# Parts of keys and queries stored once, two buffers of parts, and the last projection among the first heads' scores

**Profiler page.** How to read it: one execution, slowest core, us unless ns; L and a number is a source line. 1 busy time by engine, 2 the same in 40 slices (tenths; PEclk the granted TensorE clock), 3 DMA queues, 4 the chain that set the end, 5 groups by cost and what they waited for, 6 DMA issues and landing times.

```text
span 176.8 us, 2874 instructions; the slowest of 8 cores (167.5 to 176.8 us)
## 1 busy us (share of the span) xinstructions
PE 154.0 (87%) x1042; PEld 113.2 (64%) x1042; DVE 105.9 (60%) x254; ACT 75.0 (42%) x120; POOL 68.2 (39%) x109
## 2 busy tenths in 40 slices
PE   7659999399996858978999998399899999999993
PEld 2148888286554635534555665284799999999981
DVE  2649612345998899996569777346673444551123
ACT  2057440330362527629336747111683463642210
POOL 1491050000242554366677999602073153510000
PEclk9965999879999687997599999789999999999999
DMA  6899999999996997997303032500037336000003
GB/s 157 223 305 186 154 227 264 171 296 303 187 321 142 165 345 169 192 329 312 85 35 119 5 119 66 174 1 0 4 119 223 133 124 226 11 4 0 0 0 119
DMA packets 15405, 26.58 MB, mean 150 GB/s; under 512 B 2619, under 2 KB 10331, under 8 KB 15003
## 3 DMA queue, kind: packets, MB, share of 16 engines
q1 hardware_dynamic: 10608, 22.62, 46.5%
q0 software_dynamic: 1840, 1.13, 5.8%
q10 hardware_dynamic: 2944, 2.66, 5.0%
HBM read 21.99 MB, written 5.24 MB: 154 GB/s over the span
## 4 chain that ended last, share of the span: by engine, by line
PE 47%; DMA 26%; POOL 11%; DVE 6%; ACT 4%; SPq 2%; issue 2%; ACTq 1%; DVEq 0%
PE bank L718 20%; DMA stack_k<-k_part 12%; PE st_ps L718 10%; DMA w_raw<-weights 10%; POOL pt L411 5%; PE st_ps L735 4%; DMA stack_q<-q_part 4%; POOL w_lo L303 4%; PE bank L735 3%; PE bank L796 3%; DVE bank L604 3%; PE bank L838 2%; PE st_ps L823 2%; DVE k_rest L589 2%; POOL x L426 1%
## 5 line engine op out<-in xcount | busy, mean ns | idle before, releaser
L303 POOL TENSOR_TENSOR w_lo<-w_raw,w_hi 128x1024 fp32r<-128x1024 f32 x14 | 34.2, 2441 | 30.2 <-ACT w_hi L438 30.2
L604 DVE CUSTOM_DVE_ANT_0 bank<-bank,mask_qk_sb 128x512 f32<-128x512 f32 x64 | 34.3, 577 | 9.1 <-PE bank L796 8.7
L477 ACT ACTIVATE pt<-st_ps 128x640 f32<-128x640 f32 x32 | 22.2, 704 | 16.5 <-PE st_ps L823 15.9
L438 ACT CAST w_hi<-w_raw 128x1024 fp32r<-128x1024 f32 x22 | 23.0, 1047 | 7.9 <-DMA w_raw<-weights 7.4
L411 POOL TENSOR_SCALAR_AFFINE_SELECT pt<-pt 128x128 f32<-128x128 f32 x64 | 18.9, 323 | 14.4 <-ACT pt L477 14.2
L796 PE MATMUL bank<-k_st,q_st 97*128 97x512 bf16 x64 | 19.3, 372 | 3.6 <-DVE mx L604 3.0
L303 DVE TENSOR_TENSOR w_lo<-w_raw,w_hi 128x1024 fp32r<-128x1024 f32 x11 | 14.5, 1327 | 9.4 <-ACT w_hi L438 9.4
L823 PEld LDWEIGHTS st_ps<-q_st,k_st 113*128 113x128 bf16 x128 | 12.3, 107 | 9.5 <-issue 4.2
L718 PE MATMUL st_ps<-xT,w_hi 128*128 128x256 f32 x96 | 18.2, 284 | 0.0
L823 PE MATMUL st_ps<-q_st,k_st 113*128 113x256 bf16 (+3 forms) x128 | 15.8, 253 | 1.8 <-ACT pt L477 1.8
L718 PEld LDWEIGHTS st_ps<-xT,w_hi 128*128 128x128 f32 x96 | 15.3, 192 | 0.3
(11 more groups left out here) (109 smaller groups left out, 264.4 us busy)
## 6 DMA issues: line engine op xcount, KB each, us to landing
w_raw<-weights SPq DMA_DIRECT2D x25, 512.0 KB, 5.9
stack_k<-k_part ACTq DMA_DIRECT2D x4, 384.0 KB, 10.2
k_st<-stack_k SPq DMA_DIRECT2D x4, 384.0 KB, 5.4
q_st<-stack_q SPq DMA_DIRECT2D x4, 384.0 KB, 7.7
pt<-x SPq DMA_DIRECT2D x4, 256.0 KB, 4.5
stack_k<-k_part ACTq DMA_DIRECT2D x4, 256.0 KB, 9.6
k_st<-stack_k SPq DMA_DIRECT2D x4, 256.0 KB, 5.2
stack_q<-q_part SPq DMA_DIRECT2D x4, 192.0 KB, 6.7
```

The costliest lines, as they stand in the source:

```text
L303: eng.tensor_tensor(w_lo[:, n % SLOTS, :], w_raw[:, n % RAW, :], w_hi[:, n % SLOTS, :].bitcast(F32), ALU.subtract).then_inc(done, 1)
L438: act.copy(w_hi[:, n % SLOTS, :], w_raw[:, n % RAW, :]).then_inc(w_hi_done, 1)
L477: act.activation(pt_h[h % PT_RING], st_ps[h % 2][:, 0:ST_W], ACT.Exp, scale=1.0 / HD).then_inc(exp_done, 1)
L604: dve.tensor_tensor_reduce(out, out, mask_qk[:, S - n:S], 1.0, NEG, ALU.add, ALU.max, mx[:, h % 4, t:t + 1]).then_inc(maxed, 1)
```

**Old kernel.**

- median of 3 runs: 177.96 us (177.23 to 179.67)
- the profiled execution: 178.6 us; span 176.8 us (core 5, the slowest)
- spans of the cores: 167.5 to 176.8 us
- busy, share of the span: PE 87%, PEld 64%, DVE 60%, ACT 42%, POOL 39%
- DMA: 26.58 MB, mean 150 GB/s; HBM read 21.99 MB, written 5.24 MB
- chain that ended last: PE 47%, DMA 26%, POOL 11%, DVE 6%, ACT 4%
- the DMA in the chain: `stack_k<-k_part` 12%, `w_raw<-weights` 10%, `stack_q<-q_part` 4%
- `stack_k<-k_part`, issue to landing: 10.2 us for 384 KB, 9.6 us for 256 KB
- `k_st<-stack_k`, issue to landing: 5.4 us for 384 KB

**Computes.**

```python
def attn(h):                                   # B=4, S=512, H=32, D=16
    q, k, v = jnp.split(h @ w_attn + b_attn, 3, axis=-1)     # each to (B, S, H, D)
    scores = jnp.einsum('bqhd,bkhd->bhqk', q, k) / 16
    scores = jnp.where(causal, scores + slopes[:, None, None] * rel[None], -inf)
    out = jnp.einsum('bhqk,bkhd->bqhd', softmax(scores), v).reshape(B, S, 512)
    return out @ w_proj + b_proj
def ffn(h):
    return (silu(h @ w_gate.T) * (h @ w_up.T)) @ w_down.T
x = x + attn(layernorm(x))
x = x + ffn(layernorm(x))
```

**Change tried.** The three parts of a group are stored once each, and the loads read a part once for each of the rows that it fills. There are two buffers of parts, the second in memory used later (`x1`, `inverse`, `attn`). The stores of a group are issued ahead of the weight chunks and of the loads of the group before. The last of the four projections is cut into four pieces of six matmuls that stand between the scores of heads 0 to 3, and the values are projected, six matmuls each, between those of heads 4 to 11.

```diff
-    stack_q = nc.dram_tensor("stack_q", [G, TERMS, P, OWN], BF16, kind="Internal").ap()
-    stack_k = nc.dram_tensor("stack_k", [G, TERMS, P, S], BF16, kind="Internal").ap()
+    stack_q = nc.dram_tensor("stack_q", [G, 3, P, OWN], BF16, kind="Internal").ap()
+    stack_k = nc.dram_tensor("stack_k", [G, 3, P, S], BF16, kind="Internal").ap()
...
-        q_part = sb("q_part", [P, 3, OWN], BF16)
+        quotients = sb("quotients", [P, 2 * OWN])
+        inverse, attn = quotients[:, 0:OWN], quotients[:, OWN:2 * OWN]
+        x1 = sb("x1", [P, QT, D])
+        q_part = [sb("q_part", [P, 3, OWN], BF16)[:, :, :],
+                  quotients[:, 0:3 * OWN // 2].bitcast(BF16).rearrange("p (i s) -> p i s", i=3)]
-        k_part = sb("k_part", [P, 3, S], BF16)
+        k_part = [sb("k_part", [P, 3, S], BF16)[:, :, :],
+                  x1[:, :, :].rearrange("p t d -> p (t d)")[:, 0:3 * S // 2].bitcast(BF16).rearrange("p (i s) -> p i s", i=3)]
...
         def store_keys(eng, g, i):
-            r, m = K_ROWS[i]
-            eng.dma_start(stack_k[g, r:r + m].rearrange("r p s -> p r s"),
-                          k_part[:, i:i + 1, :].broadcast_to([P, m, S])).then_inc(k_stored[i], 16)
+            eng.dma_start(stack_k[g, i], k_part[g % 2][:, i, :]).then_inc(k_stored[g % 2][i], 16)
...
+            def store(g):
                 third_parts_made(sp, g, 0)
                 store_keys(sp, g, 2)
                 third_parts_made(sp, g, 1)
+                sp.dma_start(stack_q[g].rearrange("r p s -> p r s"), q_part[g % 2]).then_inc(q_stored[g % 2], 16)
+
+            def stack(g):
+                heads = slice(g * HG, (g + 1) * HG)
+                for i, (r, m) in enumerate(K_ROWS):
+                    sp.wait_ge(k_stored[g % 2][i], (g // 2 + 1) * 16)
+                    sp.dma_start(k_st[r * HD:(r + m) * HD, heads, :],
+                                 stack_k[g, i:i + 1].rearrange("a (e h) s -> a e (h s)", h=HG).broadcast_to([m, HD, HG * S])
+                                 ).then_inc(stacked[g], 16)
+                sp.wait_ge(q_stored[g % 2], (g // 2 + 1) * 16)
                 for r, m in K_ROWS:
-                    sp.dma_start(stack_q[g, r:r + m].rearrange("r p s -> p r s"), q_part[:, 0:m, :]).then_inc(q_stored, 16)
-                for i in range(len(K_ROWS)):
-                    load_keys(i)
-                sp.wait_ge(q_stored, (g + 1) * 48)
-                sp.dma_start(q_st[0:ROW_X, heads, :],
-                             stack_q[g].rearrange("r (e h) s -> (r e) h s", h=HG)).then_inc(stacked[g], 16)
+                    sp.dma_start(q_st[r * HD:(r + m) * HD, heads, :],
+                                 stack_q[g, 0:m].rearrange("r (e h) s -> (r e) h s", h=HG)).then_inc(stacked[g], 16)
...
             sp.dma_start(mask_qk[:, :], mqk_d).then_inc(mask_in, 16)
+            store(0)
             load_chunk(4)
             load_chunk(5)
             stack(0)
+            store(1)
             load_chunk(6)
             stack(1)
+            store(2)
             load_chunk(7)
             stack(2)
+            store(3)
             load_chunk(8)
             stack(3)
...
             low(3)
             third_parts(2)
+            third_parts(3)
             low(6)
-            third_parts(3)
...
-                    if g and c == 0:
-                        for s in k_stored:
-                            act.wait_ge(s, g * 16)
-                    if g and c == 1:
-                        act.wait_ge(q_stored, g * 48)
+                    if g >= 2:
+                        for s in (k_stored[g % 2], q_stored[g % 2:g % 2 + 1])[c]:
+                            act.wait_ge(s, g // 2 * 16)
...
             parts(0)
             high(3)
+            parts(1)
             high(4)
-            parts(1)
             high(5)
             parts(2)
+            parts(3)
...
             copy_values(0)
+            act.wait_ge(rows_in, 32)
+            place_maxima(0)
+            copy_values(1)
             high(6)
-            copy_values(1)
-            act.wait_ge(rows_in, 64)
-            place_maxima(0)
-            parts(3)
...
             rests(0)
+            rests(1)
             low(4)
-            rests(1)
             low(5)
+            rests(2)
             dve.wait_ge(mask_in, 16)
             for h in range(4 * AHEAD):
                 maxima(h)
                 if h in (2, 4):
-                    rests(2, (h // 2 - 1,))
-                if h in (8, 10):
-                    rests(3, (h // 2 - 4,))
+                    rests(3, (h // 2 - 1,))
...
-                    pe.wait_ge(rows_in, 64)
+                    pe.wait_ge(rows_in, 32)
                 if t == 1 and h % HG == 0:
-                    pe.wait_ge(stacked[h // HG], 64)
+                    pe.wait_ge(stacked[h // HG], 96)
...
-            for g in range(G):
+            for g in range(G - 1):
                 project(g)
-            pe.wait_ge(small_in, 32)
             scores(0, 1)
             for h in range(4 * AHEAD):
                 scores(h, 0)
                 scores(h + 1, 1)
-                values(h // AHEAD, h % AHEAD * 4, h % AHEAD * 4 + 4)
+                if h < 4:
+                    project(G - 1, range(6 * h, 6 * h + 6))
+                else:
+                    values(h // 2 - 2, h % 2 * 6, h % 2 * 6 + 6)
```

More of the change, by code:

```diff
@@ L160, in kernel_body @@
         pv_lo = sb("pv_lo", [P, PV_RING, OWN], F32R)
-        inverse = sb("inverse", [P, OWN])
-        attn = sb("attn", [P, OWN])
-        x1 = sb("x1", [P, QT, D])
         x_in = [sem(f"x_in{t}") for t in range(TT)]
@@ L171, in kernel_body @@
         rows_in = sem("rows_in")
+        steps_in = sem("steps_in")
         small_in = sem("small_in")
@@ L193, in kernel_body @@
         part3_pool = sem("part3_pool")
-        q_stored = sem("q_stored")
-        k_stored = [sem(f"k_stored{i}") for i in range(3)]
+        q_stored = [sem(f"q_stored{u}") for u in range(2)]
+        k_stored = [[sem(f"k_stored{u}_{i}") for i in range(3)] for u in range(2)]
         stacked = [sem(f"stacked{g}") for g in range(G)]
@@ L244, in third_parts_made, with third_part @@
                 eng.wait_ge(part3_pool, 2 * (g - THIRD_BY_DVE) + c + 1)
-        def third_part(eng, c, done):
-            part, rest = ((k_part, k_rest), (q_part, q_rest))[c]
+        def third_part(eng, g, c, done):
+            part, rest = ((k_part[g % 2], k_rest), (q_part[g % 2], q_rest))[c]
             eng.tensor_tensor(part[:, 2, :], rest[:, :], part[:, 1, :], ALU.subtract).then_inc(done, 1)
         def store_keys(eng, g, i):
-            r, m = K_ROWS[i]
-            eng.dma_start(stack_k[g, r:r + m].rearrange("r p s -> p r s"),
-                          k_part[:, i:i + 1, :].broadcast_to([P, m, S])).then_inc(k_stored[i], 16)
+            eng.dma_start(stack_k[g, i], k_part[g % 2][:, i, :]).then_inc(k_stored[g % 2][i], 16)
         def qk_bank(g, c):
@@ L390, in _ @@
                 pool.dma_start(stack[ROW_X + EXTRA:K_EXP, :, :], mkq_d[:, at:at + n].rearrange("r (a s) -> r a s", a=1).broadcast_to(
-                    [STEPS, H, n])).then_inc(rows_in, 16)
+                    [STEPS, H, n])).then_inc(steps_in, 16)
             pool.dma_start(ident_b[:, :], ident_d).then_inc(small_in, 16)
@@ L397, in third_parts @@
                     pool.wait_ge(part2_done, 2 * g + c + 1)
-                    third_part(pool, c, part3_pool)
+                    third_part(pool, g, c, part3_pool)
             def low(n):
@@ L440, in parts @@
             def parts(g):
-                for c, (part, rest) in enumerate(((k_part, k_rest), (q_part, q_rest))):
+                for c, (part, rest) in enumerate(((k_part[g % 2], k_rest), (q_part[g % 2], q_rest))):
                     act.wait_ge(qk_done, 2 * g + c + 1)
-                    if g and c == 0:
-                        for s in k_stored:
-                            act.wait_ge(s, g * 16)
-                    if g and c == 1:
-                        act.wait_ge(q_stored, g * 48)
+                    if g >= 2:
+                        for s in (k_stored[g % 2], q_stored[g % 2:g % 2 + 1])[c]:
+                            act.wait_ge(s, g // 2 * 16)
                     act.activation(part[:, 0, :], qk_bank(g, c)[:, 0:part.shape[2]], ACT.Identity,
@@ L593, in rests @@
                         dve.wait_ge(part2_done, 2 * g + c + 1)
-                        third_part(dve, c, part3_dve)
+                        third_part(dve, g, c, part3_dve)
             def maxima(h):
@@ L724, in keep_warm, with project @@
                     pe.matmul(bank[2], warm[:, 0:P], warm[:, :], start=True, stop=True)
-            def project(g):
+            def project(g, steps=range(6 * KT)):
                 wh, wl = weights("qk", g, "p (k c m) -> p c k m", k=KT, c=2)
@@ L754, in project @@
                     return
-                for c in range(2):
-                    if g > 1:
+                for n in steps:
+                    c, part, k = n // (3 * KT), n // KT % 3, n % KT
```

(6 more changed lines are left out.)

**Outcome.** The kernel now needs 15.6% more time.

The changed kernel takes 207.41 us (median of 5 runs, 206.63 to 211.01) where the kernel before takes 179.29 us (177.23 to 179.67) in the same comparison: 1.156 times as long, with a 95% interval of 1.140 to 1.173. Some executions take longer, as one of the changed kernel of 211.01 us beside the profiled one of 206.8 us; medians are of all executions, ratios and intervals leave such ones out.

A forecast was written before the change was run, and what follows sets the result against it. Transfers were taken to bound the first third, with DMA engines full from 19 to 34 us; 178.0 - 3 (first shifted scores earlier) - 1.8 (weight chunk issued earlier) = about 173.2 us, range 169 to 178.

The forecast's parts named there:

- leaves those of the loads: Key parts of each group: stored bytes halve, 1.18 MB to 0.59 MB a group, while the bytes of the loads stay.
- The forecast's strongest case on the slow side: First group's loads land only at about 41 us behind the chunks, projection adds its matmuls at clock 0.77: about 181 us.
- ScalarE's wait for the buffer: ScalarE waited 15.4 us in three waits for stores from one buffer; the change takes this wait off groups 0 and 1.
- The first scores would come at 36 to 38 us: First scores, at 41.4 us before, wait for the first group's loads and start at 36 to 38 us, gaining 3.5 to 5.
- The last projection between the scores: Its 24 matmuls between heads cost TensorE some 5.6 us, partly hidden by VectorE's maxima; some 3 us of gain remain.
- the earlier issue of the weight chunk: ScalarE stood behind a weight chunk issued late at 68.94 us, 9.59 us long; earlier issue gives 1.5 to 2 us.
- The end would be as before: From 126 us on nothing changes.

**Why the prediction was wrong.**

The main cause: the new loads of the keys run on 3 or 2 of the 16 DMA engines. Their source is written as one part under a leading dimension of 3 or 2 copies. With this form alone put into the kernel before, at equal bytes, it took 212.3 us against 179.1 us. With the form alone taken out of the changed kernel, each block of 16 rows loaded by a transfer of its own (below: with the rows loaded apart), that took 182.1 us and not 207.4 us. In the changed kernel the DMA engines were busy for 0.19 of their time (3 of 16) at 74 GB/s while TensorE, VectorE and GpSimd stood and waited for loads, and for 0.13 (2 of 16) at 48 GB/s later. The packets agree: put into the kernel before, the form left bytes and larger packets as they were and took away 108 packets under 512 B; with the rows loaded apart each further transfer brought 16 of these (192 for 12), and at that rate 20 are left for the eight loads, as many as 4 x 3 + 4 x 2. That rereading the same DRAM is slow is ruled out, because the kernel with the rows loaded apart rereads it too.

That both loads of a group used the same engines is my reading of the shares, as no row names an engine: from 78 to 84 us of the changed kernel they come as 0.19, 0.16 and 0.13 in steps of 2 us (79, 64 and 48 GB/s), so as 3 and then 2 of 16, and not as 5.

How this becomes 28 us is in part an estimate: a load of 384 KB on 3 engines and one of 256 KB on 2 put 128 KB on each engine that they use, 5.3 us at 24.5 GB/s (from the 74 GB/s for three and 48 GB/s for two), and where they use the same ones 10.7 us. The same 640 KB over 16 engines would be 1.7 us at that rate; in the full queues of the kernel before, such loads landed in 5.4 and 5.2 us. Measured is what stood behind them. The stores and weight chunks issued behind these loads, which have no such leading dimension, took 13.9 to 16.5 us (stores of 192 KB, 6.7 us before) and 18.8 us (a chunk of weights, 9.6 us in the chain of the kernel before). That their shares on those few engines held them up is argued, not shown. SyncE stood in the issue of one key load for as long as 10.1 us. Each group's loads wait for the stores behind the loads of the group before, so the delay came again with every group: TensorE waited four times for loads, 33.0 us in all, and with the rows loaded apart once, 14.0 us; ScalarE waited three times for weight chunks, 23.7 us in all. Of what the median core lost against the kernel with the rows loaded apart, about 7 us lie before the first scores (49.4 against 42.4 us), 1.4 us between these and the first shifted scores, and about 16 us behind (127.5 against 111.8 us).

Point by point:

- The prediction said that the change "leaves those of the loads", their bytes, and so, tacitly, gave them the same duration. This is the step that failed: it put their cost at nothing more. The bytes were right (HBM read 21.99 MB in both kernels) and the stored ones fell as said (5.24 to 2.88 MB), but loads of 384 and 256 KB at full width had been assumed where the diff spelled a leading dimension of 3 or 2, and that cost 25.3 of the 28 us. The forecast's strongest case on the slow side, first loads behind the weight chunks at 41 us and the projection added to the scores, 181 us in all, did not contain this either. It does describe what is left without the form: with the rows loaded apart, first scores at 42.4 us and 182.1 us in all.
- ScalarE's wait for the buffer would go (15.4 us in three waits): it went. The time did not gain by it: TensorE itself had stood only 2.7 us for the last projection in the kernel before, and with the wait gone its first scores came no earlier, as follows.
- The first scores would come at 36 to 38 us instead of 41: they came at 49.4 us in the median core. Even with the rows loaded apart they came at 42.4 us, against 41.6 us before, since the first group's store of queries took 10.2 us and its load 11.1 us in full queues (slowest core). Bytes over bandwidth gave too early a time; two transfers, one after the other in a loaded queue, set it. Whether the two weight chunks issued ahead of the loads cause it was not tried.
- The last projection between the scores would be hidden in part behind VectorE's maxima, so that of 3.5 to 5 us gained some 3 us remain, a net cost of 2 us at most. With the rows loaded apart the stretch took 23.8 us against 19.0 us before, nearly 5 us more. Little could be hidden: in the kernel before VectorE was busy for 19.26 of the 21.0 us of this stretch on the slowest core, but TensorE for 18.27 us too, which leaves 2.7 us free for 24 matmuls that the prediction put at 5.6 us. With the rows loaded apart TensorE was busy in all 24.5 us of it. Placed back ahead of the scores, in the wait for the loads, the projection left a stretch of 21.0 us. The change took 24 matmuls out of a place where TensorE now stands idle (14 us on the slowest core) and put them where it is the limit. The clock adds to it: in the changed kernel TensorE's granted clock was 0.50 while it stood from 34 to 41.5 us; with the rows loaded apart it was 0.50 in the same stretch and still 0.56 on average from 43.5 to 50 us, after the wait, and the first four matmuls took 2.27 us where four had taken 1.07 us.
- Some 1.8 us would come from the earlier issue of the weight chunk that ScalarE waited for: the runs do not show them. That wait was read on the slowest core of the kernel before; its time from the first shifted scores to the end is 114.3 us and the median of the eight cores 109.7 us. With the rows loaded apart the slowest core by span has 112.3 us and the median is 111.8 us, so the median core lost 2.1 us there.
- The end would be as before: it is (the last 51 us hold 47.9 us of matmuls, as 47.7 before).

So apart from the loads' form the rest of the change is no gain: with the rows loaded apart 182.1 us, 2.2% over the kernel before (0.9% to 3.5%), and with the stores repeated as before and all else kept 185.3 us. Storing once is worth about those 3.2 us, and the rest of the change costs more than that. How much of the remaining 3 us is the projection stays open. With it put back, the median core's span fell from 178.0 to 174.2 us and the slowest core's from 180.0 to 178.5 us, in single executions on two chips; but the median time was 182.5 us beside 178.2 us of the kernel before. What the order of the stores and the second buffer cost was not tried by itself.

**What to carry to other kernels.**

Read the outermost dimension of every transfer's source in a diff before counting its bytes: here a copy written as a leading dimension of 3 or 2 left about 3 or 2 of 16 engines at work (DMA shares of 0.19 and 0.13), and the stores and weight chunks queued behind it took 13.9 to 18.8 us. In this trace, waits for transfers together with such shares were its mark, where full queues had a share of 1.04. And work that is moved to let something start earlier should be moved out of a stretch that is full into one that waits: look at how much of its engine is free where it goes, and check first when the awaited data can land, by the durations of its transfers one after the other and not by bytes over bandwidth, on all cores.

**What the runs showed of the hardware.**

- The DMA engines moved 74 GB/s at a share of 0.19 and 48 GB/s at 0.13 in the changed kernel. Taken as 3 and 2 of 16 at work, that is 24 to 25 GB/s for each, by my estimate from these numbers.
- Some issues on SyncE's queue lasted far longer than others: in the changed kernel those of the first two key loads of a group together lasted 10.8, 8.9 and 8.3 us in the three later groups, one of them alone 10.1 us; in the kernel before with the same load form it was a store behind the loads that took 8.9 us. Without that form the longest issue of a store or load of parts was 2.1 us, with the stores repeated and the rest of the change kept, and 0.72 us in the others.
- The first scores, which wait for the first group's loads, start at other times on other cores: 39.4 to 45.5 us with the rows loaded apart, 39.9 to 48.3 us with the projection put back, in single executions. As the slowest core is the metric, 1.5 us were left on it of a gain of 3.8 us in the median core.
